# A fused mix, attention and quantised-FFN kernel: other load order, bo added by DMA, v projected token-major, last iteration reordered

## The edit

- Loads: bqkv is loaded as three rows and turned by TensorE instead of being loaded column by column; the second FFN weight block and bo are issued behind the gathers of the first mix weights; GpSimd's queue takes one of these gathers; 35 instead of 30 warm-up matmuls.
- bo: instead of GpSimd's tensor_tensor into xb, a DMA adds bo to x in place once the unit is mixed.
- v: the mixed x is the stationary operand, so v comes out token-major; the transposes and one copy go. Its bias is added to the attention output, as the softmax rows sum to 1.
- Last iteration: another order on all engines; the seventh unit's FFN output is also added by DMA.

```diff
-WARM_START = 30
+WARM_START = 35
-            def residual(u, t0=0, t1=SUB):
-                pool.wait_ge(x_loaded[u], 32)
...
-                nc.gpsimd.tensor_tensor(xb[:, u % 2, t0:t1], x_sb[:, u, t0:t1],
-                                        bo_row[:].to_broadcast([P, t1 - t0, T]), ALU.add) \
-                    .then_inc(xb_done, t1 - t0)
+            def add_bo(u):
+                if u == 0:
+                    pool.wait_ge(bo_loaded, 16)
+                pool.wait_ge(mix_done, SUB * (u + 1))
+                nc.gpsimd.dma_start(x_sb[:, u], bo_row[:].to_broadcast([P, SUB, T]),
+                                    accum_op=ALU.add).then_inc(bo_added[u], 16)
...
+            add_bo(0)
             gather_mix_w(nc.gpsimd, 2, 1)
+            add_bo(1)
+            for s in range(UNITS + 2):
                 if 0 <= s - 3 < FOLDED:
                     accumulate(s - 3, 1)
+                if is_unit(s + 2):
+                    add_bo(s + 2)
                 if 0 <= s - 2 < FOLDED:
                     accumulate(s - 2, 0)
...
# TensorE: v
-                for c in range(TC):
-                    mm = nc.tensor.matmul(ps_v[:], wqkv_f[:, c, 2 * D:3 * D], xc[:, u % 2, c, :],
-                                          start=(c == 0), stop=(c == TC - 1))
-                mm.then_inc(v_done, 1)
-            def turn_v(u):
...
+                    for c in range(TC):
+                        mm = nc.tensor.matmul(ps_v[:, t * D:(t + 1) * D], xc[:, u % 2, c, tok],
+                                              wqkv_f[:, c, 2 * D:3 * D],
+                                              start=(c == 0), stop=(c == TC - 1))
+                mm.then_inc(v_done, 1)
# TensorE: start, and last iteration
             keep_warm(WARM_START)
+            turn_bqkv()
...
-            turn_v(UNITS - 1)
             transpose(UNITS - 1, 0)
             transpose(UNITS - 1, 1)
             attend(UNITS - 1)
-            ffn(UNITS - 3, 0)
             project_out(UNITS - 1, 0)
             project_out(UNITS - 1, 1)
+            ffn(UNITS - 3, 0)
             convolve(UNITS - 1)
             ffn(UNITS - 3, 1)
# ScalarE: start
+            load_ffn_w(0)
+            nc.scalar.dma_start(bqkv_rows[:], bqkv.rearrange("(k d) -> k d", d=D)) \
+                .then_inc(bqkv_loaded, 16)
             nc.scalar.dma_start(wqkv_f[:], wqkv.rearrange("(c p) f -> p c f", p=P)) \
                 .then_inc(wqkv_loaded, 16)
...
             gather_mix_w(nc.scalar, 0, 1, range(JB - 1))
+            load_ffn_w(1)
+            nc.scalar.dma_start(bo_row[:, 0, :], bo.partition_broadcast(P)).then_inc(bo_loaded, 16)
             nc.scalar.dma_start(wo_f[:], wo).then_inc(wo_loaded, 16)
# ScalarE: attention output, last iteration
-                nc.scalar.activation(o_t[:], ps_o, ACT.Copy).then_inc(o_done, 1)
+                nc.scalar.activation(o_t[:], ps_o, ACT.Identity, bias=bqkv_sb[:, 2:3]) \
+                    .then_inc(o_done, 1)
...
-            copy_transposed(UNITS)
             magnitude(STEPS - 1, 0)
             magnitude(STEPS - 1, 1)
+            copy_transposed(UNITS)
# VectorE: start
             band_matrix()
+            lengths()
             block_max(0, 0)
             block_max(0, 1)
             block_limits(0)
+            quantise(0)
             block_max(1, 0)
             block_max(1, 1)
-            quantise(0)
-            lengths()
             bias_parts()
# VectorE: last iteration
+            gate_open(UNITS)
...
+            round_sum(UNITS, 1)
+            residual_sum(UNITS - 1, 0)
+            residual_sum(UNITS - 1, 1)
+            masked_sum(UNITS - 1, 0)
+            masked_sum(UNITS - 1, 1)
+            round_back(UNITS)
+            clip_high(UNITS)
+            gate_open(STEPS - 1)
+            clip_low(UNITS)
+            block_max(STEPS - 1, 0)
+            block_max(STEPS - 1, 1)
+            block_limits(STEPS - 1)
```

More of the change, by code:

```diff
@@ L100, in adaln_attn_ffn_kernel @@
         wq_t = sb("wq_t", [P, TC, N], BF16)
+        bqkv_rows = sb("bqkv_rows", [3, D], F32)
         bqkv_sb = sb("bqkv_sb", [P, 3], F32)
@@ L128, in adaln_attn_ffn_kernel @@
         k_t = sb("k_t", [P, 2, TOK], F32)
-        v_t = sb("v_t", [P, TOK], F32)
         v_sb = sb("v_sb", [P, 2, SUB, D], F32)
         ident_f = sb("ident_f", [P, P], F32)
-        xb = sb("xb", [P, 2, SUB, T], F32)
         x2 = sb("x2", [P, 3, SUB, T], F32)
@@ L160, in adaln_attn_ffn_kernel @@
         ffn_out = sb("ffn_out", [P, 2, SUB, N], BF16)
-        result = sb("result", [P, 2, SUB, T], F32)
+        result = sb("result", [P, SUB, T], F32)
         ps_mix = [pb(f"ps_mix{t}", [P, TC, P], F32) for t in range(SUB)]
@@ L176, in adaln_attn_ffn_kernel @@
         x_loaded = [sem(f"x_loaded{u}") for u in range(UNITS)]
+        bo_added = [sem(f"bo_added{u}") for u in range(UNITS)]
         cond_loaded = sem("cond_loaded")
         mix_w_loaded = [sem(f"mix_w_loaded{i}") for i in range(TILES)]
+        mix_w_rest_loaded = sem("mix_w_rest_loaded")
         wqkv_loaded = sem("wqkv_loaded")
@@ L187, in adaln_attn_ffn_kernel @@
         stored = [sem(f"stored{t}") for t in range(SUB)]
-        FOLDED = UNITS - 2
+        FOLDED = UNITS - 1
         x2_stored = [[sem(f"x2_stored{u}_{t}") for t in range(SUB)] for u in range(FOLDED)]
@@ L203, in adaln_attn_ffn_kernel @@
         neg_len_done = sem("neg_len_done")
+        bqkv_turned = sem("bqkv_turned")
         bq_done = sem("bq_done")
@@ L224, in adaln_attn_ffn_kernel @@
         k_copied = sem("k_copied")
-        v_t_copied = sem("v_t_copied")
-        v_turned = sem("v_turned")
         v_copied = sem("v_copied")
@@ L234, in adaln_attn_ffn_kernel @@
         o_done = sem("o_done")
-        xb_done = sem("xb_done")
         conv_done = sem("conv_done")
@@ L275, in turned, with gather_mix_w @@
             return ps_tr[:, :, t0 * P:t1 * P]
-        def gather_mix_w(queue, u, t, batches=range(JB)):
+        def gather_mix_w(queue, u, t, batches=range(JB), loaded=None):
             i = SUB * u + t
@@ L285, in gather_mix_w @@
                                 cond_w[bass.ds(k, 1)].rearrange("k c d -> (k c) d")) \
-                    .then_inc(mix_w_loaded[i], 16)
+                    .then_inc(loaded or mix_w_loaded[i], 16)
         @block.sync
@@ L307, in store @@
                     else:
-                        sp.wait_ge(last_result_done, SUB * (u - FOLDED) + t + 1)
-                        nc.sync.dma_start(out_v[SUB * u + t], result[:, u - FOLDED, t, :]) \
+                        sp.wait_ge(last_result_done, t + 1)
+                        nc.sync.dma_start(out_v[SUB * u + t], result[:, t, :]) \
                             .then_inc(stored[t], 16)
@@ L322, in _ @@
             gather_mix_w(nc.sync, 0, 0)
-            gather_mix_w(nc.sync, 0, 1, (JB - 1,))
             for u in range(1, UNITS):
@@ L336, in _ @@
             for t in range(SUB):
-                sp.wait_ge(stored[t], 16 * (UNITS - FOLDED))
+                sp.wait_ge(stored[t], 16)
                 for r in range(2):
-                    sp.wait_ge(added[r][t], 16 * (FOLDED // 2))
+                    sp.wait_ge(added[r][t], 16 * ((FOLDED + 1 - r) // 2))
         @block.gpsimd
@@ L357, in _ @@
             pool.wait_ge(mix_w_zeroed, 1)
+            gather_mix_w(nc.gpsimd, 0, 1, (JB - 1,), mix_w_rest_loaded)
             gather_mix_w(nc.gpsimd, 1, 1)
-            def residual(u, t0=0, t1=SUB):
-                pool.wait_ge(x_loaded[u], 32)
+            def add_bo(u):
                 if u == 0:
                     pool.wait_ge(bo_loaded, 16)
-                if u >= 2:
-                    pool.wait_ge(x2_done, SUB * (u - 2) + t1)
-                nc.gpsimd.tensor_tensor(xb[:, u % 2, t0:t1], x_sb[:, u, t0:t1],
-                                        bo_row[:].to_broadcast([P, t1 - t0, T]), ALU.add) \
-                    .then_inc(xb_done, t1 - t0)
+                pool.wait_ge(mix_done, SUB * (u + 1))
+                nc.gpsimd.dma_start(x_sb[:, u], bo_row[:].to_broadcast([P, SUB, T]),
+                                    accum_op=ALU.add).then_inc(bo_added[u], 16)
             def accumulate(u, t):
@@ L376, in accumulate @@
                                     accum_op=ALU.add).then_inc(added[u % 2][t], 16)
-            pool.wait_ge(amax_done, SUB)
-            residual(0, 0, 1)
+            add_bo(0)
             gather_mix_w(nc.gpsimd, 2, 1)
[L381 to L386, removed]
+            add_bo(1)
+            for s in range(UNITS + 2):
                 if 0 <= s - 3 < FOLDED:
                     accumulate(s - 3, 1)
-                if is_unit(s + 1):
-                    pool.wait_ge(ysum_done, SUB * s + 1)
-                    residual(s + 1, 1, 2)
+                if is_unit(s + 2):
+                    add_bo(s + 2)
                 if 0 <= s - 2 < FOLDED:
@@ L407, in mix @@
                 pe.wait_ge(x_loaded[u], 32)
-                pe.wait_ge(mix_w_loaded[SUB * u + t], 16 * JB)
+                if u == 0 and t == 1:
```

(81 more changed lines are left out.)

## The program it belongs to

```python
# x (64, 32, 512); per batch b a 32x32 matrix W[cond[b]]; D = 128, T = 512
y   = einsum('bct,bcd->bdt', x, W[cond])                  # mix
qkv = y @ Wqkv + bqkv                                     # q, k, v of 128 each
att = softmax(q @ k.T / sqrt(128)) @ v                    # inside each batch of 32 tokens
x   = x + att @ Wo + bo
g   = sigmoid(conv5(masked_mean(x, length)))              # one gate for each token
xq, wq = quantise(x * g), quantise(ffn_weight)            # fp8 e4m3, blocks of 32, power-of-two scales
x   = x + bfloat16(xq @ wq.T + ffn_bias)
```

## Baseline

| | before |
|---|---|
| median of 3 runs | 148.29 us (146.53 to 149.22) |
| the profiled execution: time, span | 149.05 us, 147.4 us |
| busy share TensorE, VectorE, ScalarE, GpSimd | 85%, 80%, 44%, 25% |
| one iteration of the loop (one transpose of v at 79.63, the next at 92.75 us) | 13.12 us |
| wait of VectorE for the first scores, ending at 25.62 us | 4.32 us |
| clip (h_min) of 128x1024 at 126.12 us, with GpSimd quiet | 0.68 us |
| one projection (q or k) of a unit in the loop, at 84.73 us | 1.89 us |
| mean granted TensorE clock | 0.919 |

### One profiled run, no edit

One profiled execution on the slowest core, in us unless ns is written; L12 is line 12 of the kernel. 1 busy time (PEld: TensorE's weight loads), 2 busy tenths in 40 slices (PEclk: granted clock), 3 DMA queues, 4 the chain that ended last, 5 costly groups with the idle time before them and its releaser, 6 DMA issues. The chain is left out here.

```text
span 147.4 us, 2704 instructions
## 1 busy us (share of the span) xinstructions
PE 125.2 (85%) x742; PEld 86.9 (59%) x742; DVE 118.2 (80%) x268; ACT 65.0 (44%) x154; POOL 36.8 (25%) x49
## 2 busy tenths in 40 slices
PE   6964799998999779999999999999988975076971
PEld 2424677886895568569857866985764541043330
DVE  6378860839989987888998999899999968983971
ACT  0530603643483165238537823853652392017350
POOL 7326200300603301240262055026205522002000
PEclk9996559999999968999999999999999999855799
DMA  4598422013040080185196027206600544103033
GB/s 77 189 385 297 157 83 66 8 45 107 7 149 6 6 285 5 40 255 74 38 256 141 4 75 151 58 2 147 142 0 6 78 91 71 40 4 52 19 142 142
DMA packets 11697, 14.38 MB, mean 98 GB/s; under 512 B 4770, under 2 KB 5282, under 8 KB 11682
## 3 DMA queue, kind: packets, MB, share of 16 engines
q1 hardware_dynamic: 7762, 8.65, 17.2%
q0 software_dynamic: 2016, 3.18, 13.9%
q10 hardware_dynamic: 1904, 2.37, 5.0%
HBM read 6.85 MB, written 7.34 MB: 96 GB/s over the span
## 5 line engine op out<-in xcount | busy, mean ns | idle before, releaser
L367 POOL TENSOR_TENSOR xb<-x_sb,bo_row 128x512 f32<-128x512 f32 x16 | 20.2, 1262 | 74.5 <-DVE h_round L950 43.3
L425 PE MATMUL ps_qk<-xc,wqkv_f 128*128 128x256 f32 x128 | 34.0, 415 | 0.9 <-ACT xc L624 0.8
L425 PEld LDWEIGHTS ps_qk<-xc,wqkv_f 128*128 128x128 f32 x128 | 26.1, 209 | 8.3 <-issue 4.7
L412 PE MATMUL ps_mix<-mix_w,x_sb 128*128 128x128 f32 x128 | 17.7, 295 | 3.1 <-DMA mix_w<-in_L_cond_weights_dram 3.1
L412 PEld LDWEIGHTS ps_mix<-mix_w,x_sb 128*128 128x128 f32 x128 | 16.7, 209 | 4.1 <-issue 4.0
L484 PE MATMUL ps_wo<-wo_f,o_t 128*128 128x512 f32 x30 | 15.5, 600 | 1.0 <-DVE x L840 0.5
L522 PE MATMUL ps_ffn<-wq_t,xq_t 128*128 128x512 bf16 x56 | 16.1, 415 | 0.0
L436 PE MATMUL ps_v<-xc,wqkv_f 128*128 128x256 f32 x64 | 15.3, 382 | 0.0
L849 DVE SCALAR_TENSOR_TENSOR masked<-pos_f,len_f,x 128x512 f32<-128x512 f32 x16 | 15.1, 941 | 0.3
L375 POOL DMA_DIRECT2D out_dram<-ffn_out x12 | 10.3, 859 | 16.7 <-ACT ffn_out L696 16.3
L696 ACT ACTIVATE ffn_out<-ps_ffn 128x512 bf16<-128x512 f32 x14 | 8.5, 604 | 12.3 <-PE ps_ffn L522 12.3
(11 more groups left out here) (80 smaller groups left out, 170.2 us busy)
## 6 DMA issues: line engine op xcount, KB each, us to landing
x_sb<-in_x_dram SPq DMA_DIRECT2D x7, 512.0 KB
out_dram<-x SPq DMA_DIRECT2D x12, 256.0 KB, 2.2
out_dram<-ffn_out POOLq DMA_DIRECT2D x12, 256.0 KB, 3.6
ffn_w_f<-in_L_ffn_weight_dram ACTq DMA_DIRECT2D x2, 512.0 KB, 6.6
out_dram<-result SPq DMA_DIRECT2D x4, 256.0 KB, 2.0
mix_w<-in_L_cond_weights_dram SPq DMA_DIRECT2D x53, 4.0 KB, 1.6
wqkv_f<-in_L_attn_Wqkv_dram ACTq DMA_DIRECT2D x1, 768.0 KB, 10.7
x_sb<-in_x_dram SPq DMA_DIRECT2D x2, 256.0 KB, 8.1
```

What stands on the lines that cost most here:

```text
L367: nc.gpsimd.tensor_tensor(xb[:, u % 2, t0:t1], x_sb[:, u, t0:t1], bo_row[:].to_broadcast([P, t1 - t0, T]), ALU.add) \
L412: mm = nc.tensor.matmul(ps_mix[t][:, c, :], x_sb[:, u, t, c * P:(c + 1) * P], mix_w[:, u, t, :], start=True, stop=True)
L425: mm = nc.tensor.matmul(ps_qk[:, which, :], wqkv_f[:, c, which * D:(which + 1) * D], xc[:, u % 2, c, :], start=(c == 0), stop=(c == TC - 1))
```

## A guess before measuring

VectorE and TensorE were taken as nearly full in each 13.12 us iteration, with TensorE binding after the change. 148.3 - 4 (start) - 4 (loop) - 2.7 (tail) = 137.6 us, with 1 us allowed 138.5 us, range 134 to 144 us.

## Timing with the edit

Change in run time: -8.3%.

The changed kernel takes 135.03 us (median of 10 runs, 134.34 to 137.70) against 148.20 us (10 runs, 146.24 to 149.22): a ratio of 0.917, with a 95% interval of 0.911 to 0.923, or 13.2 us less. The ratio compares only the fast executions of each kernel (147.4 and 135.1 us in the mean), so it is not 135.03/148.20 = 0.911, and by it the gain is 12.3 us. The profiled execution of the changed kernel took 136.62 us (span 135.0 us), 1.6 us over the median; its matmuls from 127 to 130 us ran at the low clock, so sizes in the tail are taken from other runs as well.

A forecast was written before the change was run, and what follows sets the result against it.

The forecast's parts named there:

- the loop: Iterations of 13.12 us: TensorE binds at about 12.7 us; 0.4 us in five, about 1 us in two, 4 us together.
- the start: Up to the first mix and projections: an earlier mix and part of the clock loss saved, together about 4 us.
- the tail: Last iteration: the new order puts the convolution 2.5 us earlier and the magnitudes first, about 2.7 us.
- The first: Before the first mix: sending 768 KB of loads behind the gathers lets it begin 1.5 us earlier.
- The second: First mix and projections: the longer warm-up closes the gap and saves part of the clock loss (1.8 + 2.3 us).
- Allowance: Whole kernel: 1 us added for the eight new accumulating transfers.
- the way to the slower side: Transfers of bo hold residual_sum by 1.5 us in eight iterations, the start gains nothing: 153 us; chance of slower 0.04.

## Afterwards

### Why the prediction was right, and where its sizes were off

The forecast was 138.5 us (134 to 144), the kernel took 135.03 us against 148.20 us. The direction and the range held; the gain came out as 13.2 us where 9.7 us were forecast. Of the three terms the loop was sized rightly, the start was put too high and the tail too low.

**Main cause.** Two parts carry the gain in nearly equal shares: taking bo's additions off GpSimd, and the new order of the last iteration. Undone alone in the changed kernel they cost 4.9 us (139.89 us) and 4.8 us (139.86 us). The token-major v is worth 1.9 us (136.89 us when undone), the five more warm-up matmuls 1.8 us (136.85 us), the order of the loads 0.1 us (135.09 us). The two small ones are near the spread of the runs, and the traces support them: from one unit's convolution to the next (an interval below, about one iteration) the changed kernel with v transposed took longer, by 1.9 us in the sum of seven intervals, and with 30 warm-up matmuls the first mix took 3.57 instead of 2.02 us. The five sum to 13.4 us, but that doesn't show that they are independent: the additions and v overlap by 1.6 us in the loop, as shown below, and the low clock near 53 us, which cost the kernel before about 1.7 us in its profiled execution, is in none of them.

**Start, forecast 4 us, worth 1.8 to 2.5 us.** Two steps went into it. The first, that moving 768 KB of loads behind the gathers of the mix weights lets the first mix begin 1.5 us earlier, failed outright: it began at 12.96 us before and at 13.53 us after, at 12.71 to 13.86 us in the other kernels with the changed start, and the old order of the loads put back changed nothing. ScalarE's queue did issue its first gathers 1.3 us earlier (from 4.4 instead of 5.7 us); what holds them back was not isolated. From 9 to 13 us the DMA share was 1.09 before and still 0.93 after. The second, that the longer warm-up keeps the clock up, held: with 35 matmuls TensorE idles 1.5 instead of 3.07 us before the mix, the granted clock stays at 1.00 instead of falling to 0.50, and the mix takes 2.02 instead of 3.75 us. The Trainium skill, "TensorE: Matmul & The Clock Gate" (section "What's actually happening"), says that the engine's clock is halved when it has been idle; the trace agrees, 0.50 after 3.07 us without a matmul. But the size was read from one execution whose low stretch was long (projections at 6.07 us). With 30 matmuls in the changed kernel the mix was as slow (3.57 us) and the projections were at full clock again (3.69 us). Put alone into the kernel before, the five more matmuls brought 2.5 us (145.78 us) and the first convolution to 33.59 us, where it came at 36.89 us before and at 33.41 us in the changed kernel: in the traces the warm-up is nearly all of the start's gain.

**Loop, forecast 4 us, measured 4.1 us.** The forecast gave 0.4 us to each of five iterations, in which TensorE would bind after the change, and 1 us to each of the two without the last matmuls. The kernel before with 35 warm-up matmuls, which has no low clock in the loop, took 78.33 us for the six intervals from the first convolution to the seventh, and the changed kernel 74.20 us. The two without the last matmuls shrank by 1.32 and 0.77 us, the next three by 0.33 to 0.57 us and the sixth, which holds no mix, by 0.81 us. The mechanism was right too: beside GpSimd's addition the clip takes 1.38 instead of 0.68 us and a masked sum 1.26 instead of 0.75 us; without them VectorE's work in an interval falls from 12.15 to 11.12 us, and TensorE binds with 12.42 busy of 12.54 us. The Trainium skill, "GPSIMD Engine Reference" (section "8. Key points"), says that GpSimd contends with VectorE's instructions that have two inputs in SBUF. The traces agree: the stretched ones read two such tensors (h_round and limit, pos_f and x2), and the residual sum (x plus the projected attention output), which reads PSUM and one tensor in SBUF, took 0.68 us although it overlapped with the same addition.

With the additions alone put back the six intervals grew by 3.98 us, with the transposed v alone by 1.76 us. Together that is 5.7 us where both make 4.1 us: beside the additions VectorE sets the pace, and what v spares TensorE is worth little there. The additions' 4.9 us also hold 1.64 us of the last iteration, where no addition runs; 1.0 us of that was a wait of VectorE for matmuls at the low clock, in the one execution that was profiled.

**Tail, forecast 2.7 us, worth 4.8 us.** VectorE works through the last two units without a pause, so its waits are the gain. The forecast counted the wait of 3.05 us before the last floor step, and not the 1.38 us before the floor step ahead of it, where ScalarE also copied transposes before the magnitudes. With the old order put back alone these two waits were 4.2 us together and a third was 0.5 us; the stretch from the seventh convolution to the last clip shrank from 23.81 to 19.23 us with the same 17.9 us of work. ScalarE in the kernel before, ahead of the last floor step at 135.13 us:

```profile
133.39 1.02 ACT L689 ACTIVATE xq_t<-ps_tr 128x1024 bf16<-128x1024 bf16 x1 [0.31 <-PE ps_tr L503]
134.31 1.32 ACT L637 ACTIVATE h_mag<-x,gain 128x512 bf16<-128x512 f32 x2
```

The copy itself is only 1.02 us of the 3.05 us. Ahead of it in ScalarE's list stands the copy of an FFN output (0.60 us), before both copies ScalarE waited for TensorE, which ran at 0.50 from 130 to 135 us after standing still for 6.18 us, and the first magnitude takes another 0.7 us.

**Allowance, 1 us for the new transfers, and the way to the slower side,** by which the transfers that add bo come late and hold the residual sum by 1.5 us in each of eight iterations. Neither came. The eight transfers took 4.9 us each (median) from issue to landing and doubled the DMA share of an interval (0.37 to 0.75), stores of x landed after 3.7 instead of 2.2 us, and no engine on the path waited for one of them: they are issued when a unit is mixed, about an iteration or more before the sum that reads them.

**What was luck.** The start was too high by 1.5 to 2.2 us and the tail too low by 2.1 us, so these two errors cancel, and with the allowance the forecast still lay 3.5 us above the measured time. About 2 us of the gain are tied to no term. Part of them may lie behind the last convolution: from there to the end, two executions with the old tail (the kernel before, and the same with 35 warm-up matmuls) took 17.7 and 19.4 us, and five with the changed tail 17.4 to 18.9 us. Neither the clock there nor the seventh unit's addition by DMA was tested alone. The forecast's own sum is 138.6 us, not 138.5, and its slower case adds up to 153.6 us, not 153.

### What to carry to other kernels

Where two engines are both nearly full, compare each instruction's duration beside a GpSimd operation with the same one alone: two stretches of 0.5 to 0.7 us in an iteration were worth 4.9 us in all. Size a saving interval by interval, since it is worth more at the pipeline's ends, where the second engine has less to do (0.8 to 1.3 us, against 0.3 to 0.6 us in between). Savings on two engines that are both nearly full overlap, so undoing each alone doesn't give shares that add up. In a drain, the gain of a new order is the sum of all waits of the engine that has the most work left, so list them all with their releasers before taking the longest one for the whole.

### What was not expected of the hardware

- The length of a low-clock stretch differs between executions that look alike. After 3.07 and 3.01 us without matmuls the clock fell to 0.50 in both kernels, but stayed there for about 10 us in one (from about 12 to 22 us) and about 3.5 us in the other (from about 13.5 to 17 us). The kernel before, timed 7 times beside the experiments, shows a mean clock of 0.919 in two executions of 149.3 us and 0.953 in one of 146.43 us; part of its spread is the clock.
- A second low stretch of the kernel before, near 53 us (the q projection there takes 3.29 instead of 1.89 us), came right after TensorE had waited 0.77 and 0.94 us within 2 us. It isn't in the trace of the kernel before with 35 warm-up matmuls, although the order of the work is the same there, so it was not tied to a cause.
- Loads of 768 KB more or less ahead of the gathers left the first mix where it was, within the 1.2 us by which it moves between executions.
